# Dense attention scores from stacked query parts over all 128 array rows, with the front results taken over one entry later

### What does this kernel compute?

```python
h = jnp.maximum(_layernorm(x), 0.0)
q = _heads(h @ Wq + bq); k = _heads(h @ Wk + bk); v = _heads(h @ Wv + bv)
scores = jnp.einsum('bhqd,bhkd->bhqk', q, k) / np.sqrt(64)
probs = softmax(scores + where(adj, 0, -9e15))
x = x + (merge_heads(probs @ v) @ Wf + bf)
```

### What was edited?

For each pair of heads and each head, queries lie in a tile with the high parts in one half of the 128 rows and the low parts in the other (`q_both`). The high parts of the keys lie in both halves (`k_twice`), the low parts in one half beside zeros (`k_rest`). A head's scores are two matmuls over 128 rows instead of three over 64; the two heads' matmuls no longer lie in different halves of the array. ACT and DVE write each q/k result in two instructions of 64 partitions (two heads), and a DMA on ACT's queue copies the keys' high parts into the other half. The tiles have two slots, so q/k projections 2 and 3 move from the graph before into the own slot. ACT and DVE take over front results at the start of the next entry; ACT does exponentials ahead of the turned probabilities; the work of statistics, normalization, ELU, output projections and residuals lies in other entries.

```diff
+def split_hi(act, le, f, n, bank):
+    g, i = n // 2, n % 2
+    out = (le.q_both, le.k_twice)[i][score_slot(f, g)]
+    for a in range(2):
+        own = HALF[a]
+        act.activation(out[a][own, :], bank[own, :], ACT.Identity, bias=le.b_cols[own, i, g:g + 1]
+                       ).then_inc(le.qk_hi.sem, 1)
+def split_lo(dve, le, f, n, bank):
...
+    for a in range(2):
+        own, to = HALF[a], HALF[1 - a if i == 0 else a]
+        dve.wait_ge(le.qk_hi.sem, le.qk_hi.done(f, 2 * n + a + 1))
+        dve.scalar_tensor_tensor(out=lo[a][to, :], in0=bank[own, :], scalar=le.b_cols[own, i, g:g + 1],
+                                 in1=hi[a][own, :], op0=ALU.add, op1=ALU.subtract).then_inc(le.qk_lo.sem, 1)
+def double_keys(act, le, f, g):
+    act.wait_ge(le.qk_hi.sem, le.qk_hi.done(f, 4 * g + 4))
...
+    for a in range(2):
+        tile = le.k_twice[score_slot(f, g)][a]
+        act.dma_start(tile[HALF[1 - a], :].bitcast(F32), tile[HALF[a], :].bitcast(F32)).then_inc(le.twice_in[g].sem, 16)
...
-        V_AT = (0, 1, 2, 3)
-        LAST_QK_AT = (4, 5)
+        V_AT = {2: (0, 1), 3: (2, 3)}
+        OWN_QK_AT = {0: (2,), 1: (3,), 4: (4,), 5: (5,)}
+        NEXT_QK_AT = {8: (0,), 9: (1,)}
         TRANSPOSE_AT = {6: (0, 1), 7: (2,)}
-        QK_AT = (8, 9, 10, 11)
-        PROJECT_AT = (6, 7, 8, 10)
-        NORM_AT = 2
+        PROJECT_AT = {6: 0, 7: 1, 10: 2, 11: 3}
+        RESIDUAL_AT = {7: 0, 8: 1, 11: 2}
+        LAST_RESIDUAL_AT = {11: 3}
+        OWN_DOUBLE_AT = {2: 1, 6: 2}
+        NEXT_DOUBLE_AT = {10: 0}
+        STATS_AT = {0: (0, 1), 2: (2, 3)}
+        SHIFT_AT = 3
+        NORM_AT = {4: (0, 1), 5: (2, 3)}
...
-        EXP_AT = (2, 3, 4, 5)
-        ELU_AT = (3, 4, 5, 6)
+        EXP_AT = (2, 3, 5, 6)
+        ELU_AT = (3, 4, 6, 7)
...
 def scores(b, e):
...
-                pe.wait_ge(max_done.sem, max_done.done(b, 2 * e))
-                for i, (q, k) in enumerate(((s_hi[0], s_hi[1]), (s_hi[0], s_lo[1]), (s_lo[0], s_hi[1]))):
-                    for a in range(2):
-                        rows = slice(64 * a, 64 * a + AE)
-                        mm = pe.matmul(ps_s[a][:, :], q[rows, g, cols], k[rows, g, :], start=i == 0, stop=i == 2)
+                for a in range(2):
+                    pe.wait_ge(max_done.sem, max_done.done(b, 2 * e + a - 1))
+                    q = le.q_both[at][a][:, cols]
+                    pe.matmul(ps_s[a][:, :], q, le.k_twice[at][a][:, :], start=True, stop=False)
+                    pe.matmul(ps_s[a][:, :], q, le.k_rest[at][a][:, :], start=False, stop=True
+                              ).then_inc(score_ready.sem, 1)
...
 DVE slot: row_max of both heads first, then residual, fronts(att, f, e - 1), evacuate, ...
 ACT slot: fronts(att, f, e - 1), exponentials, evacuate, double_keys, context_hi, ...
```

More of the change, by code:

```diff
@@ L158, in __init__ @@
         part = 4 * APAIRS * N
-        self.s_hi = [self.at(f"a_s_hi{i}", [P, APAIRS, N], F32R, 8 * weight + i * part) for i in range(2)]
-        self.s_lo0 = self.at("a_s_lo0", [P, APAIRS, N], F32R, 8 * weight + 2 * part)
         self.adj8 = self.at("a_adj8", [P, NT, N], U8, 12 * weight)
@@ L167, in __init__ @@
         self.hT_lo = behind("a_hT_lo", [P, KT, N], F32R, part)
-        self.s_lo1 = behind("a_s_lo1", [P, APAIRS, N], F32R, 2 * part)
+        piece = 4 * N
+        inside = [self.at(f"a_half{i}", [P, N], F32R, 8 * weight + i * piece) for i in range(9)]
+        outside = [behind(f"a_half{9 + i}", [P, N], F32R, 2 * part + i * piece) for i in range(3)]
+        self.q_both = [inside[0:2], inside[4:6]]
+        self.k_twice = [inside[2:4], [inside[8], outside[0]]]
+        self.k_rest = [inside[6:8], outside[1:3]]
+        self.rest_clear = sem("rest_clear")
+        self.twice_in = [Steps(sem(f"twice_in{g}"), 32) for g in range(APAIRS)]
         self.mask = [behind(f"a_mask{i}", [P, NT, N], BF16, 3 * part + 2 * i * NT * N) for i in range(2)]
@@ L195, in __init__ @@
         self.qk_ready = steps("qk_ready", 2 * APAIRS)
-        self.qk_hi = steps("qk_hi", 2 * APAIRS)
-        self.qk_lo = steps("qk_lo", 2 * APAIRS)
+        self.qk_hi = steps("qk_hi", 4 * APAIRS)
+        self.qk_lo = steps("qk_lo", 4 * APAIRS)
         self.front_bank = [ctx.enter_context(nc.psum_tensor(f"a_ps_f{i}", [P, 512], F32)) for i in range(2)]
@@ L300, in exponential, with norm_relu @@
     act.activation(le.guest[:, t], le.feat[:, t], ACT.Exp, bias=-1.0).then_inc(le.ex_done.sem, 1)
-def norm_relu(act, le, f):
+def norm_relu(act, le, f, tiles=range(NT)):
     act.wait_ge(le.shift_done.sem, le.shift_done.done(f, 1))
     act.wait_ge(le.x1_out.sem, le.x1_out.done(f, 16))
-    for t in range(NT):
+    for t in tiles:
         act.activation(le.h1[:, t], le.h1[:, t], ACT.Relu, bias=le.shift[:, t:t + 1],
@@ L330, in elu, with norm_stats @@
                              op0=ALU.add, op1=ALU.subtract).then_inc(le.elu_done.sem, 1)
-def norm_stats(dve, le, f):
+def norm_stats(dve, le, f, tiles=range(NT)):
     dve.wait_ge(le.x1_done.sem, le.x1_done.done(f, 3 * NT))
-    for t in range(NT):
+    for t in tiles:
         dve.bn_stats(le.stats[:, t], le.h1[:, t]).then_inc(le.stat_done.sem, 1)
+    if NT - 1 not in tiles:
+        return
     dve.wait_ge(le.rstd_done.sem, le.rstd_done.done(f, 0))
@@ L373, in first_transposed_lo, with score_slot, clear_rest @@
                       ).then_inc(le.lo_done.sem, 1)
+HALF = (slice(0, P // 2), slice(P // 2, P))
+def score_slot(b, g):
+    return (b.parity + g) % 2
+def split_hi(act, le, f, n, bank):
[6 more added lines that the diff above has]
+def split_lo(dve, le, f, n, bank):
+    g, i = n // 2, n % 2
+    hi = (le.q_both, le.k_twice)[i][score_slot(f, g)]
+    lo = (le.q_both, le.k_rest)[i][score_slot(f, g)]
+    for a in range(2):
[5 more added lines that the diff above has]
+    act.wait_ge(le.qk_hi.sem, le.qk_hi.done(f, 4 * g + 4))
+    act.sem_inc(le.alone_act, 1)
+    for a in range(2):
+        tile = le.k_twice[score_slot(f, g)][a]
+        act.dma_start(tile[HALF[1 - a], :].bitcast(F32), tile[HALF[a], :].bitcast(F32)).then_inc(le.twice_in[g].sem, 16)
+def clear_rest(pool, le):
+    for slot in le.k_rest:
+        for a in range(2):
+            pool.memset(slot[a][HALF[1 - a], :].bitcast(F32), 0.0).then_inc(le.rest_clear, 1)
+    pool.wait_ge(le.rest_clear, 4)
 def first_qk(pe, le, n):
@@ L380, in first_qk @@
         pe.wait_ge(le.const_lo, 2)
-    if n >= 2:
-        pe.wait_ge(le.qk_hi.sem, le.qk_hi.done(FIRST, n - 1))
-        pe.wait_ge(le.qk_lo.sem, le.qk_lo.done(FIRST, n - 1))
     g, i = n // 2, n % 2
@@ L393, in first_qk_hi @@
 def first_qk_hi(act, le, n):
-    g, i = n // 2, n % 2
     if n == 0:
@@ L398, in first_qk_hi @@
     act.wait_ge(le.qk_ready.sem, le.qk_ready.done(FIRST, n + 1))
-    act.activation(le.s_hi[i][:, g], le.front_bank[(n + 1) % 2][:, :], ACT.Identity,
-                   bias=le.b_cols[:, i, g:g + 1]).then_inc(le.qk_hi.sem, 1)
+    split_hi(act, le, FIRST, n, le.front_bank[(n + 1) % 2])
 def first_qk_lo(dve, le, n):
[L404 to L408, removed]
+    split_lo(dve, le, FIRST, n, le.front_bank[(n + 1) % 2])
 class Parts:
@@ L575, in _ @@
             for s in (gate_out, hmean_out, g_out, *g_in, le.raw_in, le.gate_in, le.h0_in, le.x_in, le.hmean_in,
-                      le.x1_out, le.adj_in):
+                      le.x1_out, le.adj_in, *le.twice_in):
                 sp.sem_inc(s.sem, s.credit)
@@ L747, in slot @@
                     norm_rstd(pool, le, FIRST)
+                if at == LAST:
+                    pool.wait_ge(hm_ready.sem, hm_ready.done(att, 1))
+                    clear_rest(pool, le)
             graph_slots(slot)
@@ L887, in lead @@
                         first_transposed_hi(act, le, k)
-                if at == LAST and pr >= 2:
+                if at == LAST and pr in (2, 3):
                     first_qk_hi(act, le, pr - 2)
+                if (at, pr) == (LAST, 4):
+                    double_keys(act, le, FIRST, 0)
                 if at == LAST and pr >= 4:
@@ L1025, in lead @@
                         first_transpose(pe, le, k)
-                if pr >= 2:
+                if pr in (2, 3):
                     first_qk(pe, le, pr - 2)
@@ L1246, in dense_phase @@
         ident, w_hi, w_lo, b_cols = le.ident, le.w_hi, le.w_lo, le.b_cols
-        h1, s_hi = le.h1, le.s_hi
-        hT_hi, hT_lo, s_lo, mask = le.hT_hi, le.hT_lo, [le.s_lo0, le.s_lo1], le.mask
+        h1, hT_hi, hT_lo, mask = le.h1, le.hT_hi, le.hT_lo, le.mask
         assert nc.sbuf_base == le.end
@@ L1307, in dense_phase @@
             [(("hT", k), (hi_done, k + 1), (lo_done, k + 1)) for k in range(KT)]
-            + [(("qk", n), (qk_hi, n + 1), (qk_lo, n + 1)) for n in range(2 * (APAIRS - 1))]
+            + [(("qk", n), (qk_hi, 2 * n + 2), (qk_lo, 2 * n + 2)) for n in range(2 * (APAIRS - 1))]
             + [(("v", t), (v_done, t + 1)) for t in range(NT)]
-            + [(("qk", n), (qk_hi, n + 1), (qk_lo, n + 1)) for n in range(2 * (APAIRS - 1), 2 * APAIRS)]
```

(89 more changed lines are left out.)

### What did one profiled run look like?

The page is one execution under the profiler, slowest core; times in us unless marked ns, Lnnn a source line. Parts: engine busy times, 40 slices in busy tenths (PEclk is TensorE's granted clock), DMA queues, the critical chain, the costliest instruction groups (busy, mean ns, idle before and its releaser), DMA issues.

```text
span 1932.3 us, 30372 instructions
## 1 busy us (share of the span) xinstructions
PE 1827.4 (95%) x9744; PEld 1123.6 (58%) x9744; DVE 1440.5 (75%) x2877; ACT 1034.0 (54%) x2392; POOL 542.7 (28%) x474
## 2 busy tenths in 40 slices
PE   4999999999999999888999999999999999999996
PEld 3555555555555555445666666666666666666664
DVE  3888899998899999755767676776667666767652
ACT  4455555444455545326665666566656655665552
POOL 0000011111111011024543554365336534653000
PEclk9999999999999999988999999999999999999997
DMA  3333533334453343423134133312422342232011
GB/s 90 138 133 135 189 136 135 134 137 154 138 208 138 138 154 116 153 86 115 44 120 136 46 108 136 116 65 104 141 87 87 110 140 67 99 120 83 22 40 60
DMA packets 103152, 220.23 MB, mean 114 GB/s; under 512 B 10114, under 2 KB 72084, under 8 KB 102996
## 3 DMA queue, kind: packets, MB, share of 16 engines
q1 hardware_dynamic: 93396, 205.31, 30.7%
q10 hardware_dynamic: 9600, 12.99, 1.9%
HBM read 154.32 MB, written 63.95 MB: 113 GB/s over the span
## 4 chain that ended last, share of the span: by engine, by line
PE 34%; issue 7%; ACT 6%; DVE 5%; DMA 3%; ACTq 1%; DVEq 0%; POOL 0%; SPq 0%
PE a_ps_f L1543 12%; PE a_ps_p L1596 7%; PE a_ps_o L1609 6%; PE a_ps_s L1585 6%; PE a_ps_m L1543 3%; ACT a_prob L1489 2%; DVE a_raw L325 2%; ACT a_h L307 2%; DMA a_rdn_all<-rdn_rows_scratch 1%; DVE a_prob L1675 1%; DMA rdn_rows_scratch<-a_rdnT 1%; ACTq L1465 1%; ACT a_s_hi L1453 1%; ACT a_guest L294 1%; DVE a_res L1713 0%
## 5 line engine op out<-in xcount | busy, mean ns | idle before, releaser
L1175 DVE SCALAR_TENSOR_TENSOR g_prob<-g_g_all,g_qb,g_adjT 128x512 f32<-128x512 f32 x768 | 539.9, 774 | 61.0 <-PE g_ps_o L1046 59.9
L1046 PE MATMUL g_ps_o<-g_prob,g_h 128*33 128x512 f32 x1536 | 377.5, 599 | 9.2 <-DVE g_prob L1175 9.2
L1489 ACT ACTIVATE a_prob<-a_prob,a_neg_max 128x512 f32<-128x512 f32 x384 | 273.5, 714 | 126.4 <-DVE a_neg_max L1675 126.4
L1675 DVE CUSTOM_DVE_ANT_0 a_prob<-a_ps_s,a_mask 128x512 f32<-128x512 f32 x384 | 249.2, 686 | 81.1 <-PE a_ps_s L1585 79.4
L1046 PEld LDWEIGHTS g_ps_o<-g_prob,g_h 128*33 128x33 f32 x1536 | 87.1, 110 | 240.7 <-issue 155.7
L1596 PE MATMUL a_ps_p<-a_ident,a_prob 128*128 128x128 f32 x1536 | 211.4, 281 | 16.2 <-ACT a_prob L1489 16.2
L1596 PEld LDWEIGHTS a_ps_p<-a_ident,a_prob 128*128 128x128 f32 x1536 | 165.9, 142 | 89.3 <-issue 58.9
L1662 DVE SCALAR_TENSOR_TENSOR a_s_lo<-a_ps_f,a_b_cols,a_s_hi 128x512 fp32r<-128x512 f32 x92 | 69.1, 751 | 192.2 <-ACT a_s_hi L1453 160.1
L1609 PE MATMUL a_ps_o<-a_probT,a_v 128*64 128x512 f32 x768 | 207.7, 619 | 3.8 <-DVE a_context L1700 2.6
L725 POOL TENSOR_TENSOR g_rstd<-g_mv,a_minus_half 128x4 f32<-128x4 f32 x16 | 19.2, 1203 | 630.3 <-DVE g_mv L1095 614.9
L1495 ACT ACTIVATE a_probT<-a_ps_p 128x512 f32<-128x512 f32 x192 | 114.1, 594 | 140.8 <-PE a_ps_p L1596 136.9
(11 more groups left out here) (156 smaller groups left out, 3778.8 us busy)
## 6 DMA issues: line engine op xcount, KB each, us to landing
g_g_all<-g_rows_scratch SPq DMA_DIRECT2D x96, 512.0 KB, 5.7
raw_scratch<-g_raw SPq DMA_DIRECT2D x16, 794.0 KB, 3.4
a_raw<-raw_scratch SPq DMA_DIRECT2D x16, 794.0 KB, 7.3
g_xin<-x SPq DMA_DIRECT2D x16, 768.0 KB, 6.2
h_scratch<-g_h SPq DMA_DIRECT2D x16, 768.0 KB, 3.4
gate_scratch<-g_gate SPq DMA_DIRECT2D x16, 768.0 KB, 5.7
a_gate<-gate_scratch SPq DMA_DIRECT2D x16, 768.0 KB, 8.9
a_h<-h_scratch SPq DMA_DIRECT2D x16, 768.0 KB, 9.4
```

The source lines that it names most:

```text
L1046: pe.matmul(ps_o[pr % 2][64 * a:64 * a + GE + 1, :], h2[att.parity][:, m, h], prob[:, n % 8], start=m == 0, stop=m == NT - 1).then_inc(pro ...
L1175: dve.scalar_tensor_tensor(out=prob[:, n % 8], in0=g_all[:, g_slot(b, pr) + a], scalar=qb[p][:, m, h:h + 1], in1=adjT[p][:, m], op0=ALU.ma ...
L1489: act.activation(tile, tile, ACT.Exp, bias=neg_max[:, h, t:t + 1], scale=-1.0, accum_out=den[:, h, t:t + 1]).then_inc(exp_done.sem, 1)
L1675: dve.tensor_tensor_reduce(out=prob[:, prob_slot(b, g, t, a)], in0=ps_s[a][:, :], in1=mask[b.parity][:, t], scale=-1.0 / AE ** 0.5, scalar ...
```

### How fast was the old version?

| what | value |
|---|---|
| time, median of 3 runs | 1930.9 us (1929.79 to 1935.47) |
| the profiled execution: its own time, its span | 1934.4 us, 1932.3 us |
| busy in the span: PE, DVE, ACT, POOL | 95%, 75%, 54%, 28% |
| 960 to 1200 us (dense): PE, DVE, ACT busy of 240 us | 234.8, 166.8, 144.8 us |
| 820 to 900 us (from graph to dense phase): PE busy, granted clock | 62.1 of 80 us, 0.88 |
| one dense slot, first score matmul of its entry 10 to that of the next slot | 1302.49 to 1368.09, 65.6 us |
| DVE, low part of a projection, 128x512 | 751 ns each |
| ACT, high part of a projection, 128x512 | 688 ns each |

### What happened to the run time?

Run time went down by 1.7%.

The change makes the kernel faster: 1898.45 us, the median of 4 runs (1895.86 to 1899.63), against 1932.81 us in the same series; the ratio is 0.9826, 95% interval 0.981 to 0.9842. The forecast was 1918 us, within 1896 to 1942, and faster. The direction held and the time lies inside the range, near its lower end; of the 34 us gained, 13 were foreseen.

What follows compares the result with a forecast made beforehand. The prediction took TensorE to bound the dense phase. Scores -3 us, waits -14 and moved projections +2 to +4 gave about -13 us, so 1918 us, with 1896 to 1942 us in 8 of 10 cases.

Steps and rivals of the forecast that it cites:

- TensorE bounds the dense phase: Dense phase, 960 to 1200 us: TensorE busy 234.8 of 240 us, DVE and ACT a third of their time free.
- The scores bring TensorE little, -13 to +4 us over 192 entries, -3 taken: Score products: four full-array matmuls take 0.92 to 1.01 us against 0.99, so -0.07 to +0.02 us an entry.
- Exponentials first and fronts an entry later take away 24 us of waits, 10 come back: TensorE's waits for row maxima and exponentials: most of 24 us go, 10 given back for new waits, so -14 us.
- DVE and ACT have room for six more front instructions a slot: Front work: 6 x 0.75 and 6 x 0.69 us a slot fit into free time, except in entries 6 to 8.
- the feared wait for the last transposed low part: Strongest way to slower: crowding on DVE keeps TensorE waiting 2 us a slot, 32 us in all; kernel 1943 us.
- Two projections moved out of the transition cost 2 to 4 us: First graph: two projections, about 4 us of TensorE, leave the transition, where TensorE idles: +2 to +4 us.

### Why the forecast had the direction and missed the size

The main cause of the measured gain of 34 us (1932.8 to 1898.5, ratio 0.9826) is that TensorE no longer steps between full-array and 64-row products for the scores, in a kernel whose order of work on ACT and DVE lets it use the time. A slot is the work on one graph, in 12 entries of two heads and 128 queries each; of the 2.1 us that a slot became shorter, 1.3 are TensorE's own work and 0.8 its waits, in 16 slots some 21 and 13 us. With the three 64-row pairs alone put back into the changed kernel, it took 1925.9 us (0.9977 of the kernel before, 0.9964 to 0.999), so that the rest of the change is worth 0.2%. With the full-array products alone put into the kernel before (timing only: the heads' rows summed, the queries' low part left out), it took 1926.3 us (0.9966, 0.9953 to 0.9979). Each half gives 5 to 6 us, both together 34: neither counts without the other.

- *TensorE bounds the dense phase.* This held: from 960 to 1200 us PE was busy 234.8 us of 240 before and 237.5 after, though DVE rose by 29 us and ACT by 21.
- *The scores bring TensorE little, -13 to +4 us over 192 entries, -3 taken.* This is the step that failed. The four full-array products cost 0.92 us, as the forecast worked out from their spacing of 0.23 us. But all three losses of 0.1 us around the pairs went, where the -3 kept more than half of one of them, and the eight transposes behind them became 0.05 us shorter, which the sum had not at all. That is 0.12 us in most entries, 1.3 us or so in a slot of 12, some 21 us in 16 slots, where the forecast had 3. The first head's scores are also complete sooner: in most entries its row maximum starts 0.84 us behind the first product, with the pairs put back 1.18. With the pairs back, PE lost another 0.6 us a slot, in the entries where it awaits what DVE does behind the maxima. Together 1.9 us of a slot's 65.4 (pairs back) against 63.5. A kernel with two full-array products and a single 64-row pair took as long as one with three pairs (65.3 and 65.4 us a slot), although only one of its three 0.23 us stretches was a pair: the step costs, not the number of pairs. In the kernel before, the weight load of the first product behind a step starts together with that product, in the changed kernel 0.23 us ahead of it. The Trainium skill, "TensorEngine Tiling (Array Packing)", section "Key Properties", says that a change of tiling mode drains TensorE. The traces agree: about 0.1 us is lost in going from full-array to 64-row products, and again in coming back. In entries where the scores follow directly on the product with the values, which works on column tiles of 64, next to nothing was saved: from the scores ahead to these 2.92 us before (1881.69 to 1884.61), 2.90 after (1849.68 to 1852.58). There the full-array scores lose 0.1 us too: their first two products take 0.57 us, from 1852.58 to 1853.15, and not 0.46.
- *Exponentials first and fronts an entry later take away 24 us of waits, 10 come back.* The net size was about right, -13 where -14 was forecast. The visible waits in a steady slot fell from 1.49 us (0.77, 0.51 and 0.21) to 0.69 (0.34 and 0.35), some 13 us in 16 slots. The reason was told too simply. Putting the exponentials first in the kernel before made it slower, 1960.5 us (1.0149), with 21.2 us of new waits for turned probabilities; and with pairs in the new order a slot is only 0.2 us shorter than before. The runs fit waits that fell because the order and the earlier first maxima came together; which part of the order does it was not tried.
- *DVE and ACT have room for six more front instructions a slot.* This held: half-height instructions cost 749 and 683 ns, as the full-height ones did (751 and 688), and the feared wait for the last transposed low part was 0.35 us a slot, not 2.
- *Two projections moved out of the transition cost 2 to 4 us.* This did not come. The dense phase began 4.0 us sooner and its first two slots took 0.6 us longer, where a slot otherwise gained 2.1, so the early start was paid back there (with one wait of 6.7 us for a low part and one of 6.3 us for a key copy); the last slot, which now has two projections more, became with its tail 4.6 us shorter even so (89.2 against 93.8). PE waits there for other engines before and after, 6.9 and 7.7 us at once for a high part.

What stays open: the change's new places for statistics, ELU and projections were not tried one by one. With the exponentials behind the turned probabilities again and the front results taken over in their own entry, in the new places, the kernel took 2015.7 us (1.0434), since a projection then waits up to 3.8 us for a residual that DVE has late and runs at a granted clock of 0.50 behind it; so these parts can't be priced apart. Nor was the separate wait for each head's maximum, which the full-array products alone did not have in the kernel before.

### What carries over to other kernels?

Look at the distance between matmul starts around each change of row or column tiling, on both sides of it: work that saves columns with half-array products can lose as much at the steps, and full-array products with stacked parts can be cheaper with more columns. On an engine that is the limit, a saving only counts up to the next wait: ask for each entry whether what it awaits next is ready sooner too, or change the order of the others with it. Try a new order with the placement that it was made for; alone it may turn one wait into a longer one.

### What did the runs show of the hardware?

The loss at a step was the same for one 64-row pair and for three: 0.98 and 0.99 us around scores of 0.69 us of columns in either case. It reaches past the step: eight transposes behind 64-row products took 1.02 to 1.03 us to the next product, behind full-array ones 0.97.

Across the step the weight load did not run ahead: it started with its product (1309.24 and 1310.13 in the kernel before), and 0.23 us ahead of it where full-array products follow each other (1310.04 for 1310.27 after).

An instruction on 64 of the 128 partitions cost ACT and DVE as much as one on all: 683 and 749 ns against 688 and 751.

In the run that waited 3.63 us for a residual, TensorE's granted clock was 0.50 (1.2 GHz) from 1329.80 to 1334.50, and the products ran at about half pace.
